# Cross-attention and a mixture of experts on one core: a new hand-over between the two phases

## Chip, core and metric

The kernel runs on one NeuronCore of one Trainium2 chip (trn2). The metric is the device time of one execution in microseconds (us), less is better. Five engines work side by side and are tied together by semaphores: PE (TensorE, matrix products), ACT (ScalarE), DVE (VectorE), POOL (GpSimd) and SP (SyncE, which here only issues transfers). DMA transfers run beside them.

## The reference, cut to what matters

A batch of 8 sequences of 256 tokens, 256 wide, goes through two blocks, each behind a layer normalisation and with a residual. The first is cross-attention (16 query heads of 64, 4 key heads, rotary embedding, a relative position bias, a mask); the second a layer of 8 experts, of which each token takes the two with the largest router logits.

```python
x = x + xattn(layernorm(x), ctx, Wq, Wk, Wv, Wo, rel_pos_bias, mask)   # heads' outputs @ Wo at its end
xt = layernorm(x).reshape(2048, 256)
logits = silu(xt @ rw1 + rb1) @ rw2 + rb2
idx = top_k(logits, 2)
w = softmax(logits where chosen, else -inf)
h = silu(einsum('nd,edh->enh', xt, we1) + be1)          # 8 experts, 1024 hidden
eo = einsum('enh,ehd->end', h, we2) + be2
x = x + xt + einsum('ne,end->nd', w, eo)
```

## The kernel before

The program has two blocks of code with a barrier of all five engines between them: attention with the router, and the experts. Each engine runs its own list of instructions, written out by hand; nothing reorders them at run time, so an instruction that waits holds up all behind it on its engine.

**Attention.** The Python loop of `body` goes over the 8 batches. A batch has four groups of four heads. PE makes the scores (`scores`, L459), DVE adds the bias and takes the minimum (`score_tiles`, L951), ACT takes the exponential (L716), PE turns the result (`turn_p`, L470), ACT copies it to PT (`pt_out`, L724), PE weighs the values with it (`weigh_v`, L480), DVE divides by the sum (`normalise_o`, ON, L963), PE turns ON (`turn_o`, L493), ACT copies it to OT (`heads_out`, L735). When all four groups of a batch stand in OT, `project_out` (L504) multiplies them with Wo, in 16 products of 256 columns, which the trace shows as 32 instructions. The steps of three batches are interleaved: while batch b goes through the scores, batch b + 1 is projected, and batch b - 1 goes through what follows its last group: last turn O3, projection Y, residual and statistics on DVE (`residual` L976 and L980, then a chain of small operations to the normalised rows, L1032), turn LXT (L515), router Z (L526, tanh and copy on ACT in `gate`, product on DVE L1049), logits LG (L537), choice, and the count of earlier tokens of each expert (CNT, L549 to L552). From that, `slots` (L1093 to L1104) makes the row numbers at which the tokens' rows lie in `xs_dram`, grouped by expert, and POOL writes them there (`scatter`, L1369, four indirect DMAs per batch). Three PSUM banks `X` serve all the small jobs in turn, numbered by `Window`, `Prologue` and `Epilogue`; S (three banks) holds scores and PV (two) the weighed values.

For the last batch nothing is left to interleave: after the eighth `body` its O3, Y, LXT, Z, LG and CNT follow each other in an epilogue, with every wait in the open. Then PE adds up the tokens of each expert (L681), DVE computes tables from them (L1246 to L1327): which expert has how many tiles of 256 rows, and where each starts (`start`).

**The weights of the experts.** Products run in fp32r, so each weight is split in a high part (a copy on ACT, `round_w1` L1518 and `round_w2` L1522) and a rest (a subtraction on DVE, `rest_of_w1` L1594 and `rest_of_w2` L1599). Expert e uses buffer e % 2. The raw weights of experts 0 and 1 are loaded on SP's queue near the end of attention into the room of the bias tables (`load_w1` L200, `load_w2` L203), behind two loads of biases. All splitting stands in the second block.

**The barrier and the experts.** POOL waits until all rows are scattered (`pool.wait_ge(scat, 64 * B)`) and all engines pass the barrier. SP then reads the first entry of `start` and loads the first 256 rows to `xs` (L1455, L1457). Per tile, PE turns the rows (`turn_x`, L1472), ACT and DVE split them (xh, xl), PE makes the hidden product (`hidden`, L1483, 48 instructions), ACT applies silu (L1554), DVE splits that (hh L1572, hl L1574), and PE makes the second product (`expert_out`, L1494 and L1496); DVE takes it out and weights it (`rows_out`, L1582 to L1589) and POOL adds it to the output (L1636). Ahead of each expert's tiles ACT reads the tile range from registers, issues the loads for later experts, then splits W1 of expert e + 1 and W2 of expert e. Expert 0 has three tiles here, expert 1 one, expert 2 five.

## Time and profile before

| | |
|---|---|
| time, median of 3 runs | 814.8 us (814.63 to 814.97) |
| the profiled execution's own time | 808.76 us |
| its span, first to last instruction | 806.8 us |
| busy: PE, DVE, ACT, POOL | 718.2, 514.3, 396.8, 330.0 us |
| mean granted TensorE clock | 0.952 of full speed |
| last batch's own work | about 500 to 543 us |
| second block starts | 546.6 us |
| first product of an expert | 552.9 us |

The profiled execution is one run under the profiler and has its own time; its span leaves out what lies around the first and last instruction. A window row gives, for a stretch of the span, busy time and count of instructions of PE, of PE's weight loads (PEld), DVE, ACT and POOL, then the TensorE clock granted (1.00 is 2.4 GHz, 0.50 is 1.2 GHz), the busy share of the DMA engines and GB/s. A timeline row gives the start, the duration from the first to the last of the instructions that it merges, engine, line, operation, output and inputs, and in brackets how long the engine stood idle before it and what ended that.

### The profile page before, as it was taken

The page shows a single profiled execution, that of the slowest core. Times are in us where ns is not written, and L with a number is a line of the kernel's source. Part 1 is how long each engine was busy: PE and PEld are TensorE (multiplying, and loading weights), DVE is VectorE, ACT ScalarE, POOL GpSimd, SP SyncE. Part 2 cuts the span into 40 slices and gives each one's busy share as a digit, 9 for nine tenths or more (in the row PEclk, how much of TensorE's full clock was granted, in tenths as well). Part 3 has the DMA queues.
Part 4 walks back from the last instruction along what each step waited for, and adds up shares of the span by engine and source line. Part 5 has one row for each costly group of instructions (what it writes and reads, how often), then busy time and mean ns, then how long its engine had stood idle before and what let it go on. Part 6 is the DMA issues. An engine that isn't in the chain of part 4 may idle for free. (4 is left out here: it accounts for less than half of the span.)

```text
span 806.8 us, 15085 instructions
## 1 busy us (share of the span) xinstructions
PE 718.2 (89%) x4914; PEld 628.7 (78%) x4914; DVE 514.3 (64%) x1705; ACT 396.8 (49%) x817; POOL 330.0 (41%) x223
## 2 busy tenths in 40 slices
PE   3859999999999999999999999535989998899994
PEld 1556987987987987987977989424989997889993
DVE  2876666567567567557657544345678667887663
ACT  1444754754655655655645655015264445654431
POOL 0734715555455465465465450210323332133323
PEclk9869999999999999999999999856999999999997
DMA  8999500010010010000000006202244226642221
GB/s 282 347 335 335 161 15 0 15 41 1 14 41 3 13 40 15 2 26 15 8 21 14 14 15 221 89 32 79 40 131 143 39 46 188 193 100 38 45 47 13
DMA packets 54237, 64.93 MB, mean 80 GB/s; under 512 B 4224, under 2 KB 50464, under 8 KB 54048
## 3 DMA queue, kind: packets, MB, share of 16 engines
q1 hardware_dynamic: 36912, 39.93, 16.1%
q0 software_dynamic: 7296, 8.47, 6.1%
q10 hardware_dynamic: 9968, 15.76, 5.7%
q8 instruction: 33, 0.54, 0.3%
q14 instruction: 28, 0.23, 0.1%
HBM read 34.12 MB, written 31.07 MB: 81 GB/s over the span
## 5 line engine op out<-in xcount | busy, mean ns | idle before, releaser
L1339 POOL TENSOR_TENSOR bmask<-tb,negm_b 128x1024 f32<-128x1024 f32 x64 | 149.8, 2368 | 5.8 <-DVE nmin L951 5.6
L1636 POOL DMA_INDIRECT out_y<-eo,tok x40 | 70.1, 1752 | 189.9 <-DVE eo L1589 183.8
L716 ACT ACTIVATE tp<-tp,nmin 128x256 f32<-128x256 f32 x256 | 113.0, 503 | 49.8 <-DVE nmin L951 49.8
L480 PEld LDWEIGHTS bank<-V,PT 128*128 128x128 f32 x1024 | 123.7, 192 | 7.5 <-issue 7.1
L480 PE MATMUL bank<-V,PT 128*128 128x65 f32 x1024 | 127.6, 272 | 0.4 <-ACT PT L724 0.3
L1494 PE MATMUL bank<-W2hl,hh 128*128 128x512 f32 x304 | 112.6, 410 | 9.9 <-DVE hl L1574 9.9
L1554 ACT ACTIVATE h<-bank,b1p 128x256 f32<-128x256 f32 x152 | 70.9, 474 | 101.8 <-PE bank L1483 101.8
L724 ACT ACTIVATE PT<-bank 128x512 f32<-128x512 f32 x128 | 73.6, 590 | 53.7 <-PE bank L470 53.7
L951 DVE CUSTOM_DVE_ANT_0 tp<-bank,bmask 128x256 f32<-128x256 f32 x256 | 93.4, 419 | 9.7 <-PE bank L459 7.2
L1347 POOL TENSOR_TENSOR qhl<-qr,qhl 128x512 fp32r<-128x512 f32 x32 | 40.7, 1273 | 133.2 <-ACT qhl L698 133.2
L1483 PE MATMUL bank<-xh,W1h 128*128 128x256 f32 x304 | 86.6, 285 | 2.6 <-DVE xl L1566 1.5
L459 PE MATMUL bank<-KT,QT 128*128 128x256 f32 x512 | 82.6, 307 | 7.0 <-DVE nmin L951 4.7
L1496 PE MATMUL bank<-W2hl,hl 128*128 128x256 f32 x304 | 86.8, 286 | 0.0
L1483 PE MATMUL bank<-xh,W1l 128*128 128x256 f32 x304 | 86.0, 283 | 0.0
L1483 PE MATMUL bank<-xl,W1h 128*128 128x256 f32 x304 | 86.0, 283 | 0.0
L459 PEld LDWEIGHTS bank<-KT,QT 128*128 128x128 f32 x512 | 69.4, 201 | 12.6 <-DVE nmin L951 8.0
L1494 PEld LDWEIGHTS bank<-W2hl,hh 128*128 128x128 f32 x304 | 58.7, 193 | 25.0 <-DVE hl L1574 11.4
L470 PE MATMUL bank<-consts,tp 128*128 128x128 f32 x512 | 73.6, 277 | 0.2 <-DVE kr L937 0.2
L1369 POOL DMA_INDIRECT xs_dram<-row,slot x32 | 31.4, 981 | 100.6 <-issue 85.8
L405 PE MATMUL bank<-wq,xnT 128*128 128x512 f32 x128 | 62.3, 613 | 5.1 <-ACT xnT L694 4.6
L470 PEld LDWEIGHTS bank<-consts,tp 128*128 128x128 f32 x512 | 58.8, 144 | 6.8 <-issue 4.2
L1483 PEld LDWEIGHTS bank<-xh,W1h 128*128 128x128 f32 x304 | 58.2, 192 | 4.5 <-DVE xl L1566 1.9
(175 smaller groups left out, 1287.5 us busy)
## 6 DMA issues: line engine op xcount, KB each, us to landing
xs_dram<-pad SPq DMA_DIRECT2D x8, 2340.0 KB, 20.6
tb<-in_we ACTq DMA_DIRECT2D x6, 1024.0 KB, 6.8
bmask<-in_we ACTq DMA_DIRECT2D x6, 1024.0 KB, 6.2
xs<-xs_dram SPq DMA_DIRECT2D x20, 260.0 KB, 2.7
tb<-sym_dram ACTq DMA_DIRECT2D x1, 3072.0 KB, 20.9
cb<-in_ctx SPq DMA_DIRECT2D x8, 256.0 KB, 4.3
out_y<-x SPq DMA_DIRECT2D x8, 256.0 KB, 2.2
tb<-in_we SPq DMA_DIRECT2D x2, 1024.0 KB, 10.0
```

Source lines behind the costliest of these rows:

```text
L459: last = pe.matmul(S[i % len(S)][:, qt * N:(qt + 1) * N], QT[:, GROUPS * g + i, qt * P:(qt + 1) * P], KT[:, hl, g, :], start=hl == 0, stop ...
L470: last = pe.transpose(bk[:, j * P:(j + 1) * P], tp[:, g % 2, 4 * hp + j, kc * P:(kc + 1) * P], ident[:])
L480: last = pe.matmul(PV[hp][:, j * (D + 1):(j + 1) * (D + 1)], PT[:, u, j * P:(j + 1) * P], V[:, p, kc, g, :], start=kc == 0 and j == 0, sto ...
L716: act.activation(tp[:, g % 2, j, :], tp[:, g % 2, j, :], ACT.Exp, bias=nmin[:, g % 2, j:j + 1], scale=-1.0).then_inc(ex, 1)
L724: act.activation(PT[:, u, :], bk[:], ACT.Copy).then_inc(done, 1)
L951: dve.tensor_tensor_reduce(out=tp[:, g % 2, j, :], in0=S[i % len(S)][:, qt * N:(qt + 1) * N], in1=bmask[:, g % 2, i, qt, :], scale=1.0, sc ...
L1339: last = pool.tensor_tensor(bmask[:, g % 2, :, qt, :], tb[:, heads, shift:shift + N][:, :, ::-1], negm_b[:, p, :].unsqueeze(1).broadcast_t ...
L1483: last = pe.matmul(HB[k % len(HB)][:, 0:TILE], w[:, p, d, k * P:(k + 1) * P], x[:, d, :], start=n == 0, stop=n == len(products) - 1)
L1494: pe.matmul(EO[s][:], hh[:, k, s * P:(s + 1) * P], W2hl[:, p, k].rearrange("p a n -> p (a n)"), start=k == 0, stop=k == HH - 1, skip_group ...
L1496: last = pe.matmul(EO[s][:, 0:DM], hl[:, k, s * P:(s + 1) * P], W2hl[:, p, k, 0, :], start=False, stop=k == HH - 1, skip_group_check=True)
L1554: act.activation(h[:, k, :], HB[k % len(HB)][:, 0:TILE], ACT.Silu, bias=b1p[:, e % 2, k:k + 1]).then_inc(h_ready, 1)
L1636: pool.indirect_dma_start(out=out_rows, out_offset=bass.IndirectOffsetOnAxis(ap=tok[:, s:s + 1], axis=0), in_=eo[:, s, :], in_offset=None, ...
```

## The change

It concerns the end of attention, the barrier and the first two experts. The order of the eight `body` calls stays, except for the last.

1. **Room.** One buffer `arena` holds attention's qhl, kdup, KT and QT, and later the split weights: W2 of expert 0 where qhl was, W1 of expert 0 where kdup and KT were, W1 of expert 1 where QT was. `xs` takes the place of xn. The second W2 buffer stays in the second block.
2. **Weights during attention.** In the last `body` ACT makes the high parts of W1 and W2 of expert 0 between the O2 copy and the last PT copy, and DVE the rests ahead of `weights` and `slots` of batch 6. In the epilogue ACT makes the high part of W1 of expert 1 behind the O3 copy, and DVE the rest behind the normalised rows. In the second block expert 0 then splits only W2 of expert 1, and expert 1 only W1 of expert 2.
3. **Last projection.** For the last batch PE multiplies the first six of the eight 128-row pieces of OT ahead of O3, each half of the tokens in a bank of its own (S[0] and the bank of Y); the last two pieces follow O3, first for one half, then for the other, and DVE takes residual and statistics half by half.
4. **Router of the last batch.** Z too lies in two banks (S[1] and its own); ACT and DVE handle each half by itself, and the result goes to cT.
5. **Count.** For the last batch DVE no longer adds Mh to Macc; PE adds up Macc and the two Mh in three products right behind CNT.
6. **First rows.** SP waits for `tables` and for all scattered rows and loads the first 256 rows ahead of the barrier; POOL's own wait for the scatter goes.

```diff
+EPILOGUE = ["Y", "O3", "LXT", "Z", "LG", "CNT"]
@@ SP, end of the first block
                 store_oi(B - 1)
                 sp.wait_ge(st_oi, 16 * B)
+                sp.wait_ge(tables, 1)
+                sp.wait_ge(scat, 64 * B)
+                load_rows(sp, 0).then_inc(ld_xs, 16)
@@ PE, epilogue
-                turn_o(epi, "O3", B - 1, 3)
-                project_out(epi, B - 1, 1)
+                bk, y_done, left, count = job(epi, "Y")
+                pe.wait_ge(left, count)
+                def last_outputs(pairs, qt):
+                    for c in pairs:
+                        last = pe.matmul((S[0], bk)[qt][:, 0:DM], OT[:, c, qt * P:(qt + 1) * P], wo[:, c, :],
+                                         start=c == 0, stop=c == HC - 1, skip_group_check=True)
+                    return last
+                pe.wait_ge(*emptied(Window(B - 1, True, False), "O2"))
+                pe.wait_ge(ttr, 32 * B)
+                for qt in range(TT):
+                    last_outputs(range(HC - 2), qt)
+                turn_o(epi, "O3", B - 1, 3)
+                pe.wait_ge(*emptied(epi, "O3"))
+                last_outputs(range(HC - 2, HC), 0).then_inc(y_half, 1)
+                last_outputs(range(HC - 2, HC), 1).then_inc(y_done, 1)
...
-                pe.wait_ge(slot_ready, B)
-                pe.wait_ge(macc_ready, 1)
-                pe.matmul(PV[0][:, 0:E], ones[:], Macc[:], start=True, stop=True).then_inc(counted, 1)
+                for n, (every, chosen) in enumerate(((ones[:], Macc[:]), (ones[:], Mh[:, 0, :]), (ones[:], Mh[:, 1, :]))):
+                    last = pe.matmul(PV[0][:, 0:E], every, chosen, start=n == 0, stop=n == 2)
+                last.then_inc(counted, 1)
@@ ACT, last body and epilogue
                     heads_out(win, "O2", 2)
+                    if not a:
+                        round_w1(act, 0)
+                        round_w2(act, 0)
...
                     pt_out(win, b, 3, 3)
...
+                heads_out(epi, "O3", 3)
+                round_w1(act, 1)
+                xt_out(epi)
+                bk, done, came = result(epi, "Z")
+                for c, there in enumerate(((z_half, 1), came)):
+                    act.wait_ge(*there)
+                    act.activation(sg[:, c * M:(c + 1) * M], (S[1], bk)[c][:, 0:M], ACT.Tanh,
+                                   bias=rb1h[:, c:c + 1], scale=0.5).then_inc(z_tanh, 1)
...
@@ DVE, last body and epilogue
+                    if not a:
+                        rest_of_w1(dve, 0)
+                        rest_of_w2(dve, 0)
                     if c:
                         weights(b - 1, 1 - p)
                         slots(win, b - 1, 1 - p)
...
+                dve.wait_ge(scat, 64 * (B - 1))
+                bk, done, came = result(epi, "Y")
+                for qt, there in enumerate(((y_half, 1), came)):
+                    dve.wait_ge(*there)
+                    dve.tensor_tensor(x2[:, qt, :], (S[0], bk)[qt][:, 0:DM], xa[:, TT * (B - 1) + qt, :], ALU.add).then_inc(
+                        nstep if qt == 0 else done, 1)
...
                 normal_rows(B - 1)
-                router_silu(epi, B - 1)
+                rest_of_w1(dve, 1)
...
@@ POOL
                 scatter(B - 1, 1)
-                pool.wait_ge(scat, 64 * B)
@@ ACT, experts (DVE alike)
-                    if e == 0:
-                        round_w2(0)
-                    if e + 1 < E:
-                        round_w1(e + 1)
-                    if e > 0:
-                        round_w2(e)
+                    if 0 < e < E - 1:
+                        round_w1(act, e + 1)
+                    if e != 1:
+                        round_w2(act, max(e, 1))
```

What this moves shows in the order of the instructions. On ACT, at the end of the last `body`, the order before was this (OT is the O2 copy, then the O3 copy; PT the last copy for `weigh_v`; dd the exponential of the token weights):

```order
L735 ACTIVATE OT<-bank 128x512 [waits full0]
L724 ACTIVATE PT<-bank 128x512 [waits pv,full1]
L751 ACTIVATE dd<-dd 128x2 [waits d_ready]
L735 ACTIVATE OT<-bank 128x512 [waits full0]
L729 ACTIVATE xtT<-bank 128x512 [waits full2]
```

and now it is this (tb and bmask are the rooms into which the raw weights of experts 0 and 1 are loaded):

```order
L795 ACTIVATE OT<-bank 128x512 [waits full0]
L217 ACTIVATE arena<-tb 128x1024 [waits ld_w1_0]
L217 ACTIVATE arena<-tb 128x1024
L221 ACTIVATE arena<-tb 128x8x256 [waits ld_w2_0]
L784 ACTIVATE PT<-bank 128x512 [waits pv,full1]
L811 ACTIVATE dd<-dd 128x2 [waits d_ready]
L795 ACTIVATE OT<-bank 128x512 [waits full1]
L217 ACTIVATE arena<-bmask 128x1024 [waits ld_w1_1]
L217 ACTIVATE arena<-bmask 128x1024
L789 ACTIVATE xtT<-bank 128x512 [waits full2]
```

Three copies, two of them with a wait for a load, now stand ahead of the last PT copy and of dd, and two ahead of the xtT copy. On DVE at the same place (Mh is the choice of batch 6, the dd and row operations are `weights`, pos to slot are `slots` of batch 6, ON the last division of batch 7, x the residual):

```order
L1147 TENSOR_TENSOR Mh<-oh 128x16 [waits dstep]
L226 TENSOR_TENSOR arena<-tb,arena 128x1024 [waits w1_hi] x2
L231 TENSOR_TENSOR arena<-tb,arena 128x8x256 [waits w2_hi]
L1153 TENSOR_SCALAR dd<-dd 128x2 [waits row1_ready,d_exp]
...
L1164 TENSOR_TENSOR pos<-bank,consts 128x16 [waits full2]
...
L1173 CAST slot<-slotf 128x4 [waits dstep]
...
L1034 TENSOR_TENSOR ON<-bank,rl 128x2x2x64 [waits dstep]
L1307 TENSOR_TENSOR x<-bank,xa 128x256 [waits scat,y_half,row1_ready,st_oi]
L1314 BN_STATS st<-x 128x6 [waits nstep]
L1307 TENSOR_TENSOR x<-bank,xa 128x256 [waits full0]
```

The three arena operations are new there; slots, last ON and residual stand behind them. The residual is in halves, and the wait for the earlier scatter (scat) is on the first half. On PE the last batch's order is now this (V,PT is the last `weigh_v`, ON the O3 turn):

```order
L516 MATMUL bank<-V,PT 128x65 [waits free1]
L516 MATMUL bank<-V,PT 128x65 x3
L713 MATMUL bank<-wo,OT 128x256 [waits ttr,free0]
L713 MATMUL bank<-wo,OT 128x256 x11
L529 MATMUL bank<-consts,ON 128x128 [waits pvf,free1]
L529 MATMUL bank<-consts,ON 128x128 x3
L713 MATMUL bank<-wo,OT 128x256 [waits free1]
L713 MATMUL bank<-wo,OT 128x256 x3
```

Twelve of the 16 products with wo have moved ahead of the O3 turn; all 16 stood behind it.

## Rows read from the trace of the kernel before

**Rows 1.** Timeline of PE, 499 to 606 us: start, us, what, [idle <-ended by].

```profile
503.30 1.08 PE L480 MATMUL bank<-V,PT 128*128 128x65 f32 x8
...
507.42 8.59 PE L504 MATMUL bank<-wo,OT 128*128 128x256 f32 x32 [0.78 <-ACT OT L735]
...
550.28 1.11 PE L1472 MATMUL bank<-consts,xs 128*128 128x128 f32 x4 [12.91 <-DMA xs<-xs_dram]
...
558.90 0.39 PE L1483 MATMUL bank<-xh,W1h 128*128 128x256 f32 x1 [0.58 <-ACT h L1554]
...
564.99 0.79 PE L1494 MATMUL bank<-W2hl,hh 128*128 128x512 f32 x1 [2.55 <-DVE hl L1574]
...
604.56 0.50 PE L1494 MATMUL bank<-W2hl,hh 128*128 128x512 f32 x1 [2.17 <-DVE hl L1574]
```

**Rows 2.** Windows of the core (columns under the heading on time and profile).

```profile
507.40:510.60 3.20, 3.18 (x8) 2.62 (x9) 0.00 (x0) 0.00 (x0) 2.06 (x3) 0.54 0.33 118
...
564.90:568.60 3.70, 3.61 (x11) 3.10 (x12) 3.60 (x9) 0.00 (x0) 3.35 (x2) 0.54 0.02 0
...
600.00:610.00 10.00, 7.83 (x43) 6.82 (x42) 8.58 (x19) 5.98 (x9) 3.41 (x2) 0.83 0.49 145
...
670.00:680.00 10.00, 7.58 (x60) 7.01 (x58) 8.69 (x14) 7.30 (x13) 0.91 (x1) 1.00 0.61 220
```

**Rows 3.** Timeline of ACT.

```profile
500.68 0.60 ACT L724 ACTIVATE PT<-bank 128x512 f32<-128x512 f32 x1 [0.64 <-PE bank L470]
...
527.45 0.84 ACT L743 ACTIVATE sg<-bank,rb1h 128x256 f32<-128x256 f32 x2 [3.94 <-PE bank L526]
...
528.32 0.63 ACT L747 ACTIVATE sg<-sg 128x512 f32<-128x512 f32 x1
...
546.64 2.00 ACT L1518 ACTIVATE W1h<-tb 128x1024 fp32r<-128x1024 f32 x2 [12.56 <-PEq L208]
...
554.68 1.91 ACT L1522 ACTIVATE W2hl<-tb 128x2048 fp32r<-128x2048 f32 x1 [1.10 <-issue]
...
608.49 1.90 ACT L1522 ACTIVATE W2hl<-tb 128x2048 fp32r<-128x2048 f32 x1
```

**Rows 4.** Timeline of SP's queue: the load of W2, expert 0.

```profile
491.82 0.47 SPq L203 DMA_DIRECT2D tb<-in_we  x1
```

**Rows 5.** DMA issues: KB each, us to landing (second row: all 32, median).

```profile
tb<-in_we SPq DMA_DIRECT2D x1, 1024.0 KB, 11.5
...
xs_dram<-row,slot POOLq DMA_INDIRECT x32, 2.7
```

**Rows 6.** Timeline of DVE.

```profile
504.21 0.17 DVE L1102 CAST slot<-slotf 128x4 uint32<-128x4 f32 x1
...
516.87 0.75 DVE L980 BATCH_NORM_STATS2 st<-x 128x6 f32<-128x256 f32 x2
...
529.06 0.88 DVE L1049 SCALAR_TENSOR_TENSOR xtT<-bank,rb,sg 128x256 f32<-128x256 f32 x2 [7.41 <-ACT sg L747]
...
543.00 0.19 DVE L1327 SCALAR_TENSOR_TENSOR start<-consts,tp 128x25 int32<-128x25 f32 x1
...
556.62 2.29 DVE L1599 TENSOR_TENSOR W2hl<-tb,W2hl 128x2048 fp32r<-128x2048 f32 x1 [3.80 <-ACT W2hl L1522]
...
558.83 2.35 DVE L1594 TENSOR_TENSOR W1l<-bmask,W1h 128x1024 fp32r<-128x1024 f32 x2
...
563.79 0.42 DVE L1572 CAST hh<-h 128x512 fp32r<-128x512 f32 x1
```

**Rows 7.** Timeline of POOL: last pieces of the scatters of batches 6 and 7.

```profile
509.11 0.96 POOL L1369 DMA_INDIRECT xs_dram<-row,slot  x1 [0.30 <-issue]
...
540.95 0.97 POOL L1369 DMA_INDIRECT xs_dram<-row,slot  x1 [0.30 <-issue]
```

**Rows 8.** Chain that ended last: start, us, what.

```profile
547.60 2.64 DMA xs<-xs_dram
...
618.05 0.30 PE bank L1494
```

More of the change, by code:

```diff
@@ L1102, in slots @@
                     dve.tensor_copy(slot[:], slotf[:]).then_inc(slot_ready, 1)
-                    for tt in range(TT):
+                    for tt in range(TT if pb < B - 1 else 0):
                         dve.tensor_tensor(Macc[:], Macc[:], Mh[:, tt, :], ALU.add).then_inc(dstep, 1)
@@ L1226, in _ @@
                 normalise_o(B - 1, 3)
-                residual(epi, B - 1, 1)
+                dve.wait_ge(st_oi, 16 * (B - 1))
+                dve.wait_ge(row1_ready, B - 1)
+                dve.wait_ge(scat, 64 * (B - 1))
[4 more added lines that the diff above has]
+                        nstep if qt == 0 else done, 1)
+                    if qt == 0:
+                        chain.next()
+                        dve.wait_ge(nstep, chain.k)
+                    else:
+                        dve.wait_ge(*emptied(epi, "Y"))
+                    dve.bn_stats(st2[:, qt, :], x2[:, qt, :]).then_inc(nstep, 1)
+                    chain.next()
                 spread()
@@ L1232, in _ @@
                 normal_rows(B - 1)
-                router_silu(epi, B - 1)
+                rest_of_w1(dve, 1)
+                bk, done, came = result(epi, "Z")
+                for c in range(DC):
+                    dve.wait_ge(z_tanh, 2 * (B - 1) + 2 * c + 2)
+                    last = dve.scalar_tensor_tensor(out=cT[:, c, :], in0=(S[1], bk)[c][:, 0:M], scalar=rb1[:, c:c + 1],
+                                                    in1=sg[:, c * M:(c + 1) * M], op0=ALU.add, op1=ALU.mult)
+                last.then_inc(done, 1)
                 choose(epi, B - 1)
@@ L1514, in _ @@
             def _(act):
-                def round_w1(e):
-                    act.wait_ge(ld_w1[e % 2], 16 * (e // 2 + 1))
-                    for c in range(DC):
-                        act.activation(W1h[:, e % 2, c, :], W1s[e % 2][:, c, :], ACT.Copy).then_inc(w1_hi, 1)
-                def round_w2(e):
-                    act.wait_ge(ld_w2[e % 2], 16 * (e // 2 + 1))
-                    act.activation(W2hl[:, e % 2, :, 0, :], W2s[e % 2], ACT.Copy).then_inc(w2_hi, 1)
                 def rows_high(i):
```

99 lines of the change are left out of this document (55 added, 44 removed).

## Prediction

> **What bounds the kernel now.** I read the timeline of PE first. From 503.30, when PE weighs the last values, to its first expert product it does little: the last projection takes 507.42 to 516.01, and its longest gap, 12.9 us, ends at 550.28, when the first rows land [rows 1]. This hand-over is one chain of short steps over all engines, so what counts there is which wait ends last, not who is busy. Then the windows: in the first 3.2 us of the projection TensorE ran at 1.2 GHz almost throughout (0.54 on average) and got 8 instructions done [rows 2]; the other 24 of its 32 took the remaining 5.4 us, most of them at 2.4 GHz. One projection instruction so costs 0.40 us at the low level and 0.22 at the high one. Then ACT, the loads, DVE, POOL and SP in the same stretch [rows 3 to 8]; last the switches of experts, where PE again waits for DVE (564.99, 604.56 [rows 1]).
>
> **Part A, the last turn (weights split early, projection split): +0.6 us.** The change puts the copy of W2 of expert 0 on ACT ahead of the last PT copy (the one of 500.68, 0.60 us [rows 3]), and its subtraction on DVE ahead of the slots of batch 6 and of the last ON. That load is issued at 491.82 [rows 4] and lands 11.5 us later [rows 5], at 503.3, so ACT now stands for it while PT, and behind PT the last weighing on PE, wait. Two chains follow from 503.3.
> On DVE: copy of W2 on ACT 1.91 [rows 3], subtraction 2.29 [rows 6], with hand-offs to 507.6; then weights and slots of batch 6, some 1.5 us without their present waits, so the slot numbers come at 509.1 instead of 504.4 [rows 6]. POOL's scatter ended 7.4 us after them (its last piece issued at 509.11 [rows 7] and took the usual 2.7 [rows 5]), so it now ends at 516.5. The first half of the residual still waits for that scatter. Today the wait is hidden: the scatter has landed at 511.8 and the projection ends at 516.0. Now it binds.
> On PE: PT at 505.8, weighing 1.08 to 506.9, then 24 of the projection's 32 instructions. I give them 3.2 us at the low level, as they had before [rows 2], so 7.2 us, to 514.1; turning 0.6, ACT's copy with its hand-offs 0.8, four more instructions 0.9: first half at 516.4, second at 517.3. Both chains arrive together, at 516.4 and 516.5.
> DVE then adds and takes statistics half by half, four operations of some 0.45 us, to about 518.2; today the statistics end at 517.6 (516.87 and 0.75 [rows 6]). Bounds: +0.5 (the scatter's chain alone) and +4.6 (all instructions, turn and halves at the low level). I take +0.6, where the two chains meet. So what the split projection saves is eaten by the weights placed ahead of it.
>
> **Part B, the router in halves: -0.9.** After the last product came two tanh (0.84) and one copy of 512 (0.63) on ACT [rows 3] and two products on DVE (0.88 [rows 6]), 2.5 us with hand-offs. Now one tanh, one half copy and one product are left behind it: 0.42, 0.42, 0.45 and two hand-offs of 0.1, 1.5 us. Bounds -0.6 and -1.1. The W1 work of expert 1 goes into idle time: ACT's 2.0 into its wait for the transposed rows, DVE's 2.35 into the 7.4 us it stands before the router's product [rows 6]; without that cover it would cost at most 2.35.
>
> **Part C, the count: 0.** Two additions and one hand-over leave DVE, two small products join PE; the tables, ready at 543.2 [rows 6], come some 0.6 earlier. But the last scatter, issued at 540.95 [rows 7], lands at 543.65, and the end of the block waits for it. With the tables earlier, it is late next, so this gains nothing.
>
> **Part D, first rows ahead of the barrier: -2.2.** Today the scatter lands at 543.65, the first work after the block switch starts 3.0 us later (ACT at 546.64 [rows 3]), SP issues at 547.60, 0.97 us after the switch, and the rows land 2.64 later, at 550.24 [rows 8]. Now SP needs the same 0.97, and 0.4 for the issue itself, before it arrives: it issues at 544.7, the rows land at 547.3, SP arrives at 545.1, and if the switch again takes 3.0 from the last arrival, PE starts at 548.1, 2.2 earlier than 550.28. What the 3.0 us are made of no row shows. If they are POOL's own waking, the switch no longer binds and the gain is 2.9; if SP sees the scatter 0.9 late, as POOL sees the slots (504.4 to 505.3, when its first piece starts), it is 1.3.
> The Trainium skill ("Runtime: NRT & Kernel Launch", section on instruction fetch mechanics) says that a taken branch to code outside the prefetched pages stops an engine until that code is fetched. By that rule the 3.0 us belong to the switch itself, are paid after whoever arrives last, and the sum stays as it is; were the switch free after SP's arrival, the sum would be 0.7 lower. No run here shows yet which holds.
>
> **Part E, expert 0: -4.0.** Out of its first tile go two W1 copies on ACT (2.00 a pair [rows 3]) and two subtractions on DVE (2.35 [rows 6]); the W2 pair stays, now for expert 1. DVE's first hh, today at 563.79 behind W1l (558.83 to 561.18) and 2.6 of output rows [rows 6], comes 2.3 earlier, and so does the second product, today at 564.99 after 2.55 idle. The hidden product also ends some 0.6 earlier, since its stall of 0.58 for ACT at 558.90 goes [rows 1], and PE's gap shrinks to 0.9. After today's gap PE ran 3.7 us at 0.54 [rows 2], a loss of 1.7; after 0.9 I expect none. Together -4.0; if the clock still falls, -2.3; with an earlier rise of the clock in the hidden product -4.6. The tiles that follow are bound by PE and keep it.
>
> **Part F, experts 1 and 2: -1.0.** Expert 1 loses its W2 pair (1.9 on ACT, 2.3 on DVE): its second product comes 2.5 earlier than 604.56, and without a fall of the clock (0.83 over 600 to 610 today, a loss of 1.7 [rows 2]), so its tile ends 4.2 earlier. But expert 1 has one tile, and the copies of the next switch hang on ACT's reading of registers after that tile's rows, which moves by some 0.5 only (the same stall for ACT): W2 of expert 2, copied at 608.49 today [rows 3], is copied at 608.0. Then subtraction, output rows 2.6, hh and hl 1.15: its second product, bound by PE at 618.05 today [rows 8], comes at 616.0, with PE idle 2.3 us before it. Gaps of 2.55 and 2.17 us were followed by the low clock [rows 1, 2], but from 670 to 680, with PE idle for 2.4 in all, it stayed at 1.00 [rows 2]. So -2.0 without a fall, -0.3 with one; I take -1.0.
>
> **Sum:** 0.6 - 0.9 + 0 - 2.2 - 4.0 - 1.0 = -7.5 us. The profiled execution took 808.76 (its span 806.8), 6.0 below the median of 814.8; the same difference on the median gives 807.3. About 0.2% (1.6 us) is what a measurement of this kernel can tell from no change.
>
> **Rivals.**
> Late weights (slower). Everything in A starts at the landing of W2: A is that landing minus 502.7. Without A the other parts save 8.1, so the kernel gets slower by over 1.6 only if the load lands after 512.4, 20.6 us after its issue; just beyond, 816.5. For it: the load stands in a queue with four others of its size, and already takes 11.5 [rows 5]. Against: its issue, its queue and its neighbours stay as they are. 6%.
> The clock stays low in the loop: E -2.3, F 0, total -4.8, 810.0. For it: the low clock behind both gaps [rows 2]. Against: the gap in E shrinks to 0.9. 18%.
> Low clock in the last turn as well: A +4.6 with E -2.3, F 0: -0.8, 814.0. For it: PE now stands 2.5 us just before the early projection. Against: the clock rose within 3.2 us there. 7%.
> The projection pays in full: were W2 there at 500, PE would go through from 504.4, and DVE would end 2.6 earlier than today: A -2.6, 804.0. Against: the landing at 503.3. 5%.
> The early load does nothing (the change does not do what it says): if the switch takes 5.2 instead of 3.0 after SP's arrival, D is 0, 809.5. Against: nothing but SP's load stands newly ahead of it. 4%.
> The forecast keeps 60%.
>
> **How the numbers follow.** The forecast's own bounds are 804.3 to 809.5. The range, 804.3 to 811.5, adds the low clock in the loop and the useless load with their own spread; left out are late weights, the low clock in the turn and the full payment, 18%. Faster by over 0.2%: 60 + 18 + 5 + 4 = 87%. Within 0.2%: 7%. Slower: 6%.
>
> **What would show it.** A: an ACT copy of W2 starting at about 503.3, PT behind it at 505.3; the scatter of batch 6 landing near 516.5, and DVE's first residual half waiting for it rather than for PE. B: 1.5 us from the last router product to the logits. D: PE's first transpose 4.4 us after the last scatter's landing, not 6.6, and the rows landed before the switch ends. E: PE idle 0.9 before the first second product, clock 1.00 behind it. F: almost no gap at expert 1, one of 2.3 at expert 2. I am wrong if the residual does not wait for the scatter, if W2 lands before 500, or if the first tile of expert 0 is not at least 2.3 shorter.

## The result and the profile after

The changed kernel took **801.69 us** (median of four runs, 800.62 to 803.58) against 814.71 (809.44 to 814.97) before: ratio 0.9869, 95% interval 0.9838 to 0.99, so 13.0 us faster. The forecast was 807.3, and its range ended below at 804.3. The profiled execution took 802.51 (span 800.6). Its span is only 6.2 us shorter than that of the one profiled before: why the medians show 13.0 and these two spans 6.2 is what the first experiments are for.

PE's timeline of the changed kernel, at the places that answer to [rows 1] (start, duration, line, and in brackets the idle time before it with what ended it; rows between them are left out, here and below at each `...`):

```profile
507.17 1.31 PE L516 MATMUL bank<-V,PT 128*128 128x65 f32 x8 [1.39 <-ACT PT L784]
508.28 6.92 PE L713 MATMUL bank<-wo,OT 128*128 128x256 f32 x24
...
516.32 1.99 PE L713 MATMUL bank<-wo,OT 128*128 128x256 f32 x8 [0.69 <-ACT OT L795]
...
523.57 1.09 PE L551 MATMUL bank<-consts,row 128*128 128x128 f32 x4 [5.25 <-DVE row L1103]
...
530.49 1.03 PE L573 MATMUL bank<-rw,cT 128*128 128x8 f32 x8 [1.62 <-DVE cT L1325]
...
547.73 1.11 PE L1554 MATMUL bank<-consts,xs 128*128 128x128 f32 x4 [10.78 <-DMA xs<-xs_dram]
...
560.17 0.50 PE L1576 MATMUL bank<-arena,hh 128*128 128x512 f32 x1 [1.09 <-DVE hl L1644]
...
610.13 0.64 PE L1576 MATMUL bank<-arena,hh 128*128 128x512 f32 x1 [2.56 <-DVE hl L1644]
```

PE now waits for PT before the last weighing, then puts 24 of the projection's 32 instructions behind it and 8 after the turn. The wait for the first rows fell from 12.91 to 10.78, the one at expert 0's second product from 2.55 to 1.09. The gap at expert 1 is gone (0.06), and one of 2.56 stands at expert 2, whose first second product took 7.43 us, against 5.91 before.

The other engines, ACT, DVE and POOL in turn, for [rows 3, 6, 7]:

```profile
504.72 1.91 ACT L221 ACTIVATE arena<-tb 128x2048 fp32r<-128x2048 f32 x1 [0.45 <-DMA tb<-in_we]
506.54 0.58 ACT L784 ACTIVATE PT<-bank 128x512 f32<-128x512 f32 x1
...
506.67 2.29 DVE L231 TENSOR_TENSOR arena<-tb,arena 128x2048 fp32r<-128x2048 f32 x1 [0.94 <-ACT arena L221]
...
510.14 0.17 DVE L1173 CAST slot<-slotf 128x4 uint32<-128x4 f32 x1
...
517.73 0.42 DVE L1307 TENSOR_TENSOR x<-bank,xa 128x256 f32<-128x256 f32 x1 [5.92 <-DMA xs_dram<-row,slot]
...
518.97 0.43 DVE L1314 BATCH_NORM_STATS2 st<-x 128x6 f32<-128x256 f32 x1
...
542.37 0.19 DVE L1420 SCALAR_TENSOR_TENSOR start<-consts,tp 128x25 int32<-128x25 f32 x1
...
545.75 0.06 DVE L1661 MEMSET meta<- 128x2 f32 x1 [3.19 <-PEq L241]
...
515.04 0.96 POOL L1462 DMA_INDIRECT xs_dram<-row,slot  x1 [0.30 <-issue]
...
541.24 1.14 POOL L1462 DMA_INDIRECT xs_dram<-row,slot  x1 [0.30 <-issue]
```

And its chain of waits (start, duration, what), for [rows 8]:

```profile
494.16 10.54 DMA tb<-in_we
...
515.04 2.49 DMA xs_dram<-row,slot
...
541.24 2.62 DMA xs_dram<-row,slot
...
544.87 2.81 DMA xs<-xs_dram
```

The chain of step A is there link by link: W2 lands (494.16 + 10.54 = 504.70), ACT copies it, PT stands behind it; on DVE the slots come after the subtraction, and the residual waits 5.92 us for the scatter that lands at 517.5. The second half of the projection ends at 518.31, when DVE is about to need it (518.53), so both chains meet, as forecast.

To compare executions I cut each trace into stages: at PE's first transposes of each batch's rows (the turn LXT), at DVE's first logits after the last of them, at the first transposes of the experts' rows, and at the ends of second products. Each number is the time from the event of the row above to that of its own row. The third row is called turn to turn below, from the turn of batch 6's rows to that of batch 7's:

| from, to (us) | before, traces 1, 2 | before, traces 3, 4 | changed, four traces |
|---|---|---|---|
| batch 1's turn of rows to batch 5's | 238.2, 238.2 | 241.0, 241.0 | 241.0 to 241.1 |
| to batch 6's | 49.7, 49.7 | 48.9, 48.9 | 48.9 (all) |
| to batch 7's (A) | 32.5, 32.5 | 33.7, 33.9 | 31.6 to 32.0 |
| to the logits (B) | 9.5, 9.5 | 10.2, 10.2 | 8.0, 8.0, 8.3, 9.1 |
| to the first rows' turn (C, D) | 19.0, 19.0 | 19.2, 18.8 | 16.0 to 16.3 |
| to the end of expert 0's first tile (E) | 22.1, 22.1 | 22.1, 22.2 | 18.4, 18.4, 18.4, 19.9 |
| to the end of expert 2's first tile (F) | 51.4, 51.8 | 51.5, 51.3 | 51.4 to 51.5 |
| to the last product | 171.3, 172.4 | 172.5, 171.3 | 171.3 to 171.7 |
| span | 806.8, 809.0 | 811.5, 810.5 | 800.6, 800.7, 800.2, 803.6 |

(Trace 1 is the one shown ahead of the prediction, trace 2 is of b_same, 3 and 4 are of b_trace2 and b_trace3, all below. The span also holds what lies ahead of batch 1's turn and behind the last product.)

### The profile page after: what moved, and what is told of

The parts are those of the page before. It is cut to its first block, busy times and chain, and to the rows that moved or that the text cites. A ratio compares the mean times of both kernels' runs of the same rounds, so it can differ in the third digit from the quotient of the medians.

```text
span 800.6 us, 15088 instructions
## 1 busy us (share of the span) xinstructions
PE 718.6 (90%) x4918; PEld 629.0 (79%) x4918; DVE 514.1 (64%) x1704; ACT 397.5 (50%) x818; POOL 332.7 (42%) x223
## 4 chain that ended last, share of the span: by engine, by line
PE 61%; DVE 16%; issue 8%; DMA 5%; ACT 4%; POOL 2%; ACTq 1%; DVEq 1%; SPq 1%; POOLq 0%
PE bank L516 10%; PE bank L1565 8%; PE bank L441 7%; PE bank L1576 6%; PE bank L540 6%; PE bank L495 5%; PE bank L506 5%; PE bank L1578 3%; DVE tp L1022 2%; DMA out_y<-eo,tok 2%; PE bank L451 2%; PE bank L562 1%; PE bank L529 1%; DMA tb<-in_we 1%; PE bank L462 1%
## 5 line engine op out<-in xcount | busy, mean ns | idle before, releaser
L1565 PE MATMUL bank<-xh,arena 128*128 128x256 f32 x608 | 112.5, 284 | 1.7 <-DVE xl L1636 1.5
L1565 PEld LDWEIGHTS bank<-xh,arena 128*128 128x128 f32 x608 | 96.1, 192 | 3.1 <-DVE xl L1636 1.9
L1440 POOL TENSOR_TENSOR arena<-qr,arena 128x512 fp32r<-128x512 f32 x32 | 41.3, 1290 | 135.7 <-ACT arena L758 135.7
L495 PE MATMUL bank<-arena 128*128 128x256 f32 x512 | 82.7, 306 | 8.1 <-DVE nmin L1022 5.8
L1565 PE MATMUL bank<-xl,arena 128*128 128x256 f32 x304 | 86.0, 283 | 0.0
L495 PEld LDWEIGHTS bank<-arena 128*128 128x128 f32 x512 | 69.1, 199 | 13.9 <-DVE nmin L1022 9.3
L1462 POOL DMA_INDIRECT xs_dram<-row,slot x32 | 31.6, 987 | 100.8 <-issue 82.3
L1576 PE MATMUL bank<-arena,hh 128*128 128x512 f32 x160 | 59.3, 410 | 5.5 <-DVE hl L1644 5.5
L1565 PEld LDWEIGHTS bank<-xl,arena 128*128 128x128 f32 x304 | 58.3, 192 | 0.0
L1576 PE MATMUL bank<-W2hl,hh 128*128 128x512 f32 x144 | 51.9, 403 | 3.9 <-DVE hl L1644 3.8
L1644 DVE TENSOR_TENSOR hl<-h,hh 128x512 fp32r<-128x512 f32 x76 | 52.6, 693 | 2.6
```

The source lines that it names most:

```text
L495: last = pe.matmul(S[i % len(S)][:, qt * N:(qt + 1) * N], QT[:, GROUPS * g + i, qt * P:(qt + 1) * P], KT[:, hl, g, :], start=hl == 0, stop ...
L1565: last = pe.matmul(HB[k % len(HB)][:, 0:TILE], w[p][:, d, k * P:(k + 1) * P], x[:, d, :], start=n == 0, stop=n == len(products) - 1)
L1576: pe.matmul(EO[s][:], hh[:, k, s * P:(s + 1) * P], W2hl[p][:, k].rearrange("p a n -> p (a n)"), start=k == 0, stop=k == HH - 1, skip_group ...
```

## The experiments

**How long does the kernel before take?** b_same, b_trace2 and b_trace3 are that kernel unchanged, a_same, a_trace2 and a_trace3 the changed one unchanged.

b_same: 

> The kernel before, unchanged. It was timed at 814.8 us and profiled at 808.76, and the changed kernel's trace shows only 8.5 us of gain from the hand-over on where the medians differ by 13.0. Theory 1: the missing 4 to 6 us are a second level of the kernel before, made of stretches that have nothing to do with the hand-over (short falls of the granted clock in the attention, some 1.5 us each): then its runs fall near 809 and near 815, and a trace at the upper level is longer in the attention (the projection of the seventh batch later than 472.6), not behind it. Theory 2: the upper level is a longer hand-over or expert stage: then that projection stands at 472.6 and the time is lost after it. Theory 3: it belongs to the chip or the moment, and all runs of one call agree within 1 us.

It ran from 807.0 to 814.74 (median 812.59); the kernel before beside it from 808.38 to 815.27 (812.66). So no two levels but a spread of 8 us on one chip: theory 3 falls. Its trace (span 809.0) has the attention of trace 1; behind expert 2's first tile it takes 1.1 us more. Both traces so far are of shorter executions; the next two runs are for longer ones.

b_trace2: 

> The kernel before once more, for a trace of another execution: its 20 other runs lie between 807.0 and 815.3, and the two traces so far (spans 806.8 and 809.0) are both of the lower half. Theory A: what a longer execution has more are falls of the granted clock of some 1.5 us each: behind the gaps at the switches to experts 3 and 5 (as in the second trace, 2.9 us more there), and two in the attention near 221 and 282 us, where the four traces of changed kernels all have them and the two of the kernel before have none. Then a trace with a span over 811 has both attention falls, 241.1 instead of 238.2 us from the first to the sixth turn of the normalised rows. Theory B: the attention is as in the two traces, and the time is in the first 120 us (transfers).

b_trace3: 

> As the run before it: the same kernel, a third trace of its own. Span 806 to 809 with an attention of 238.2 us, or 811 to 813.5 with 241.1 (theory A); or a long span with 238.2 (theory B).

813.45 and 812.49 us, spans 811.5 and 810.5. Windows of trace 1, then of b_trace2 (window and length, each engine's busy time, granted clock, DMA share, GB/s):

```profile
220.00:230.00 10.00, 9.85 (x76) 8.62 (x76) 6.53 (x31) 5.85 (x14) 7.03 (x6) 1.00 0.29 83
280.00:290.00 10.00, 10.00 (x75) 8.60 (x75) 6.43 (x31) 6.14 (x15) 7.30 (x6) 1.00 0.27 79
460.00:470.00 10.00, 8.96 (x67) 8.50 (x66) 4.61 (x22) 5.94 (x13) 8.83 (x7) 0.87 0.16 55
```

```profile
220.00:230.00 10.00, 9.85 (x63) 8.71 (x63) 6.49 (x30) 5.23 (x12) 7.59 (x6) 0.83 0.26 82
280.00:290.00 10.00, 10.00 (x65) 8.99 (x66) 6.18 (x31) 4.12 (x9) 6.47 (x6) 0.83 0.23 79
460.00:470.00 10.00, 8.61 (x73) 8.08 (x73) 5.51 (x29) 5.41 (x13) 6.60 (x6) 1.00 0.16 55
```

PE is as busy in the first two of these windows in both, yet in the second trace TensorE falls to 1.2 GHz in each of them, which costs 2.8 us in the table (241.0 against 238.2), 1.4 each; in the first trace it falls at 460 instead. All three falls come right behind a batch's count of earlier tokens (CNT, products of 8 columns); behind the counts of other batches in these stretches the clock stays up. In b_trace2 the scores behind such a count, from 281.66 on, take 2.91 us, in trace 1 the same scores, from 280.80 on, 1.67. Call the course of trace 1 the short one and that of b_trace2 the long one. In the long one the hand-over is longer too, in the instructions behind PE's waits (b_trace2; [rows 1] have the projection at 8.59, and in trace 1 the turn of ON took 0.63 and the logits 1.16):

```profile
507.45 1.09 PE L493 MATMUL bank<-consts,ON 128*128 128x128 f32 x4 [1.63 <-DVE ON L963]
...
509.31 9.32 PE L504 MATMUL bank<-wo,OT 128*128 128x256 f32 x32 [0.78 <-ACT OT L735]
...
532.70 1.85 PE L537 MATMUL bank<-rw,xtT 128*128 128x8 f32 x8 [2.67 <-DVE xtT L1049]
```

Theory A is borne out for the attention, though b_trace3 has the long course at a span of 810.5, below the 811 that I had set for it, and no falls at experts 3 and 5. What I had not written: in the two traces of the long course stages A and B are 1.3 and 0.7 us longer.

layout is the kernel before with the new places in memory alone (shortened):

```
+ arena = sb("arena", [P, 12288], F32R); xs = sb("xs", [P, SUB, ROW])
- qhl, kdup, QT, KT, xn, W1h, W1l, W2hl, xs = own tensors
+ qhl, kdup, KT, QT, W1h, W1l, W2hl[0] = parts of arena; xn = part of xs
```

> The kernel before with nothing but the new places in memory: Q, K and their transposes in the arena that later holds the split weights, the normalised rows in the tile of the first rows; no instruction moves. If the places make the clock fall near 221 and 282 us, the attention of this trace takes 241.1 us between the two turns and the median is 1 to 3 us above the kernel before. If the fall comes by chance or from the moved code, it is within 1 us of the kernel before, and the attention takes 238.2 or 241.1 as in the traces of that.

814.46 median against 813.35 (ratio 1.0015, 0.9993 to 1.0036); its trace has the short course (238.25). The places cost nothing that can be told, and one trace doesn't show them to bring the long course.

a_same: 

> The changed kernel, unchanged. By theory 1 its median is 8 to 9 us below the lower level of the kernel before (800 to 801), and its profile's span follows the number of short falls of the clock in the attention: with two of them 800.6 as before, with none 797 to 798. By theory 2 the change also removes a stage of the upper level, and the medians differ by 13 on this chip too.

803.03 against 812.66 (ratio 0.9886, 0.9853 to 0.9919): 9.6 us side by side, neither 8 to 9 nor 13.

a_trace2: 

> The changed kernel, for another trace. In the long course (241.1 us between the second and the sixth turn of rows) it should again take 31.8 to 32.0 to the next turn, 24.0 to 24.2 to the first rows, and a span of 800 to 803.5 by how many switches of experts have a low clock. In the short course (238.2) by its stages 2 us less, 798 to 801: then it stands 8 to 9 below the kernel before's short executions. If only long courses come, the change itself brings the long course more often.

a_trace3: 

> As the run before it, a third trace of the changed kernel's own executions: 238.2 or 241.1 us between the second and sixth turn of rows, and the stages behind it as said there.

802.11 and 805.45, both in the long course by its length; in a_trace3 the two falls stand in the windows 340:350 and 400:410 (0.83 each) and not at 220 and 280. a_trace3 is 3.4 us longer in span than a_trace2. Of these, 0.8 are in the stage to the logits, where the clock stayed low, and 1.5 at expert 0, where it fell; the rest is spread over other stages:

```profile
531.09 1.84 PE L573 MATMUL bank<-rw,cT 128*128 128x8 f32 x8 [1.62 <-DVE cT L1325]
...
561.72 0.50 PE L1576 MATMUL bank<-arena,hh 128*128 128x512 f32 x1 [1.82 <-DVE hl L1644]
```

Over all runs of this study the kernel before has a median of 813.2 (65 runs, 807.0 to 816.2), the changed one 802.5 (12 runs, 800.6 to 805.5): 10.7 us. Side by side on one chip it was 13.0 and 9.6.

**Step A.** w_after_pt and projection_whole, on the changed kernel:

```
  heads_out(win, "O2", 2)
- if not a: round_w1(act, 0); round_w2(act, 0)
  batches(act, body)
+ round_w1(act, 0); round_w2(act, 0)
- if not a: rest_of_w1(dve, 0); rest_of_w2(dve, 0)
  normalise_o(B - 1, 3)
+ rest_of_w1(dve, 0); rest_of_w2(dve, 0)
```

> The changed kernel with the split of expert 0's weights moved behind the last PT copy on ACT and behind the last ON on DVE. My step A held that the split placed ahead of PT eats what the divided projection saves: PT waits for W2 (1.39 us idle on PE), the slots of batch 6 come after the subtraction, and the residual waits 5.9 us for that scatter. If so, PE goes from the weighing into the projection without the low clock, the statistics end some 2 us earlier, and the time is 1.8 to 2.8 us below the changed kernel of this call. Rival: DVE's split of the weights (4.65 us) now ends after the projection and the residual waits for it: no gain, or up to 1 us slower.

801.48 (800.28 to 804.1) beside the changed kernel's 803.03 (801.05 to 804.85), ranges that overlap; turn to turn takes 30.8 instead of 31.9. PE, DVE and POOL there:

```profile
504.93 1.08 PE L516 MATMUL bank<-V,PT 128*128 128x65 f32 x8
505.85 5.40 PE L713 MATMUL bank<-wo,OT 128*128 128x256 f32 x24
...
512.37 1.99 PE L713 MATMUL bank<-wo,OT 128*128 128x256 f32 x8 [0.69 <-ACT OT L795]
...
509.68 2.28 DVE L231 TENSOR_TENSOR arena<-tb,arena 128x2048 fp32r<-128x2048 f32 x1
515.88 0.42 DVE L1305 TENSOR_TENSOR x<-bank,xa 128x256 f32<-128x256 f32 x1 [3.92 <-DMA xs_dram<-row,slot]
...
508.21 1.25 POOL L1460 DMA_INDIRECT xs_dram<-row,slot  x1 [0.30 <-issue]
509.76 3.03 POOL L1460 DMA_INDIRECT xs_dram<-row,slot  x1 [0.30 <-issue]
513.10 0.96 POOL L1460 DMA_INDIRECT xs_dram<-row,slot  x1 [0.30 <-issue]
```

PE does what was expected: no idle, 24 instructions in 5.40 us at the high level instead of 6.92. But 1.1 was won, not 2. The rival isn't what held it back, as DVE stood idle for 3.92 us: the residual still waits for the scatter, whose third piece took POOL 3.03 us beside the subtraction of W2, instead of 0.96.

```
- EPILOGUE = ["Y", "O3", "LXT", ...]        + EPILOGUE = ["O3", "Y", "LXT", ...]
- PE: last_outputs(...) around turn_o       + turn_o(epi, "O3", B - 1, 3); project_out(epi, B - 1, 1)
- DVE: halves of x2 with y_half             + residual(epi, B - 1, 1)
```

> The changed kernel with the last projection in one piece behind the turned outputs, and the residual in one piece; the weights still split ahead of PT. From turn to turn of the last two batches' rows the changed kernel takes 31.96 us. My step A held that the weights cost what the split projection saves: then this run takes 34 to 36.5 (PT late by 4, the projection behind it, 8.6 to 9.4 us at the low clock). If the split projection saved nothing, as the residual waits for the scatter anyway, it stays at 32 (within 0.5).

807.7 in one run; turn to turn 37.9, 6.0 more than the changed kernel's mean of 31.9:

```profile
508.57 1.08 PE L529 MATMUL bank<-consts,ON 128*128 128x128 f32 x4 [2.80 <-DVE ON L1018]
...
510.43 10.07 PE L540 MATMUL bank<-wo,OT 128*128 128x256 f32 x32 [0.78 <-ACT OT L779]
```

So with the weights ahead of PT the divided projection, with its residual in halves, is worth 6.0, above the 34 to 36.5 that I had set for this run. Behind the longer wait the first 6 us of the projection run at 1.2 GHz (granted clock 0.50, 17 of the 32 instructions) and the rest at 2.4; it takes 10.07 us in all, and the whole of it stands behind the turn.

**Step B.** router_whole puts `router_hidden`, `gate` and `router_silu` back for the last batch.

> The changed kernel with the last router in one piece again (one bank, two tanh and one copy, two products), W1 of expert 1 split where the change has it. From the last turn of rows to the logits the kernel before took 9.48 us in its first trace and 10.2 in the traces of its long course, the changed one 7.98. My step B gave 0.9 (bounds 0.6 and 1.1). If it is the halves alone, this run takes 8.9 us (8.6 to 9.1); if TensorE's low clock in the logits (1.16 or 1.85 us there before, 1.03 now) also goes with the halves, 9.4 to 10.2.

9.60 from turn to logits, beside 7.96 to 9.12 in the changed kernel. With the halves the logits' products came after 1.62 idle and took 1.03 in three of four traces; whole, they came after 2.67 and took 1.51 here. So the halves give 1.05 of wait, and this execution lies in the second theory's range (9.4 to 10.2): the low clock in the logits mostly went with the halves, not always (1.84 in a_trace3). 803.0 us in all: the clock did not fall at expert 2 in this execution (gap 2.15 there), which gave 1.8 back.

**Step D.** pool_waits adds `pool.wait_ge(scat, 64 * B)` behind the last scatter; d_undone also moves the load back:

```
- sp.wait_ge(tables, 1); sp.wait_ge(scat, 64 * B); load_rows(sp, 0).then_inc(ld_xs, 16)    # block 1
+ load_rows(sp, 0).then_inc(ld_xs, 16)                                                   # block 2
+ pool.wait_ge(scat, 64 * B)
```

> The changed kernel with POOL's wait for the last scatter put back at the end of its first block; the first rows still load ahead of the barrier. In the kernel before the first work after the switch came 3.0 us after the scatter's landing, in the changed one 1.9 after it and 0.85 after SP's issue. If the 3.0 us were POOL's own waking, DVE's first work in the second block is back at 2.9 to 3.1 us after the landing; the rows land 3.8 after it as before, so PE's first turn and the time stay (within 0.3). If the 3.0 belong to the switch itself, paid after whoever arrives last, nothing changes against the changed kernel (1.9).

The last piece is issued at 541.49 and lands 2.61 later, at 544.10. DVE's first work behind the switch:

```profile
547.29 0.06 DVE L1662 MEMSET meta<- 128x2 f32 x1 [4.48 <-PEq L241]
```

That is 3.2 us after the landing, against 1.9 in the changed kernel (545.75 against 543.86). The first rows and the time stay (802.45 in one run), since those rows land later than the switch. So of the 3.0 of the kernel before at least 1.3 were POOL's way from that wait to the switch.

> The changed kernel with the first rows loaded behind the barrier again, and POOL's wait for the last scatter back in front of it. My step D: rows 2.2 us later at PE (bounds 1.3 and 2.9). By the run with POOL's wait, the switch then gives its first work 3.0 to 3.2 after the landing of the scatter, SP issues 0.95 later and the rows land 2.7 after that: 6.7 us from the landing to PE's first turn instead of 3.85 in the changed kernel, so 2.85 later. If SP's issue ahead of the barrier only moves the wait into the switch, less than 1.3.

808.82 in one run. From the logits to the first rows it takes 19.3 us, 3.2 more than the changed kernel's mean of 16.1 (2.85 was expected): the switch waits for POOL (first work at 548.77, again 3.2 after the landing), then SP issues, then the rows come. The rest of the longer time isn't stage D: later stages and the start were longer in this execution, by 1.1 us behind expert 2's first tile.

```profile
548.77 0.06 DVE L1660 MEMSET meta<- 128x2 f32 x1 [4.53 <-PEq L241]
...
552.59 1.11 PE L1553 MATMUL bank<-consts,xs 128*128 128x128 f32 x4 [13.95 <-DMA xs<-xs_dram]
```

**Steps E and F.** w1_in_loop and f_undone, on the changed kernel (DVE's side alike):

```
- heads_out(epi, "O3", 3); round_w1(act, 1)      + heads_out(epi, "O3", 3)
- if 0 < e < E - 1: round_w1(act, e + 1)         + if e < E - 1: round_w1(act, e + 1)
```

```
- if e != 1: round_w2(act, max(e, 1))            + if e > 0: round_w2(act, e)
```

> The changed kernel with W1 of expert 1 split in expert 0's first tile again (two ACT copies, two DVE subtractions of 2.35 us), ahead of the W2 pair. My step E said: the first second product waits for hh behind that subtraction, 2.3 us longer, and the gap of over 2 us is followed by the low clock, 1.7 more. So from the first turn to the end of the first second product it takes 22.1 us like the kernel before, not 18.4; about 3.7 to 4.0 longer, which stays to the end. Rival: the clock does not fall and it is 2.3 longer; or the time comes back at expert 1, as the gain there did at expert 2: 0.

Expert 0's first tile ends 20.3 us after its rows, against 18.4 in three of the changed kernel's traces: 1.9 longer, and the stages behind it take what they took (804.24 in one run). The first rival was right, in this execution: behind the gap the clock stayed up.

```profile
561.92 0.50 PE L1574 MATMUL bank<-arena,hh 128*128 128x512 f32 x1 [2.21 <-DVE hl L1642]
```

> The changed kernel with expert 1's W2 pair back in expert 1 (ACT copy and DVE subtraction), nothing of it in expert 0. My step F gave 1.0 us to moving it; the trace shows the 4.2 us won at expert 1 given back whole at expert 2 (its second product 2.6 us late and at the low clock). If the trace is right, undoing it costs 0 (within 0.3), and expert 0, now without a copy and a subtraction in its first tile, gains up to 1.1 us there (its second product's wait of 1.09): total 0 to -1.1. By the forecast's step it is 1.0 slower.

803.08 median against 803.03: no difference in six runs each. In the trace, expert 0's first tile takes 17.0 instead of 18.4, and from there to the end of expert 2's first it takes 51.5 as before. From the end of expert 0's first tile to the end of expert 1's it takes 39.5 us, against 35.4 in the changed kernel. So the 4.1 us that W2's copy and subtraction cost in expert 1 come back at expert 2, whose second product then starts with no gap (0.01), and step F is worth nothing. The 1.3 of expert 0 don't show in the medians; the trace has low clock behind the switches to experts 3 and 5 (second products of 7.46 and 7.28 us instead of 5.9), where the changed kernel's four have none. Whether this version has such falls more often, one trace doesn't show.

**A version that is faster than both.** best and best2 are one kernel: the edits of w_after_pt and f_undone, with one more:

```
- rest_of_w2(dve, 0)          # behind normalise_o(B - 1, 3)
+ rest_of_w2(dve, 0)          # behind the tables, the last work of DVE in block 1
```

> The changed kernel with expert 0's weight split behind the last PT copy and the last ON, of which W2's subtraction goes behind the tables (DVE stands there 3.2 us for the block's end), and with expert 1's W2 pair back in expert 1. In the run with the whole split behind ON the residual waited for DVE, and the first rows came only 0.8 us earlier; without W2's 2.29 us there the residual should follow the projection, 2 us earlier, so the first rows come 2.5 to 3 us earlier than in the changed kernel, counted from the last batch's turn of rows. Undoing the pair gave 1.27 in its trace. Together 3.5 to 4.5 below the changed kernel, 797.5 to 799.5 by the runs. Rival: the scatter of the last batch, not the residual, sets the first rows (POOL's chain): then only the router's part counts, and it is 1 to 2.

799.21 (796.6 to 800.76) against 813.35, ratio 0.9826 (0.9794 to 0.9858). Turn to turn takes 28.6, and the residual now waits for PE:

```profile
507.90 5.40 PE L713 MATMUL bank<-wo,OT 128*128 128x256 f32 x24
...
515.69 0.42 DVE L1304 TENSOR_TENSOR x<-bank,xa 128x256 f32<-128x256 f32 x1 [3.88 <-PE bank L713]
...
540.47 2.28 DVE L231 TENSOR_TENSOR arena<-tb,arena 128x2048 fp32r<-128x2048 f32 x1
...
543.75 0.06 DVE L1659 MEMSET meta<- 128x2 f32 x1 [0.99 <-PEq L241]
```

> The version with expert 0's weight split behind PT and ON, its W2 subtraction behind the tables and expert 1's pair in expert 1, timed again beside the kernel before: a median of 797.5 to 800.5, a ratio of 0.980 to 0.986, and in its trace 28.5 to 28.8 us from turn to turn of the last rows (31.96 in the changed kernel, 33.8 in the long executions of the kernel before).

798.27 (792.84 to 799.65) against 812.91, ratio 0.98 (0.9769 to 0.983); turn to turn 29.0. Over both, the median of 11 runs is 798.8, 3.7 below the changed kernel's 802.5.

## Why the prediction was wrong

**The step that failed is the sum's last sentence, "the same difference on the median gives 807.3"**, and below it the sizes of A first, then of B, D, E and F. I took the 6 us between the profiled execution and the median of three for something that the change leaves alone. In the traces 4.3 of it are the difference between trace 1 and the long course, and some 2 of these 4.3 lie in A and B, the very stages that the change shortens. Of the 5.6 us between 807.3 and 801.7, 1.6 are the median of three (814.8, where 65 runs have 813.2), 0.8 the four runs of the result (801.7, where 12 have 802.5), and 3.2 the change: 10.7 between those medians, not 7.5. By the stages (means of the traces in the table):

| term | forecast | against the short course | against the long course |
|---|---|---|---|
| A, last turn | +0.6 | -0.7 | -1.9 |
| B, router | -0.9 | -1.1 | -1.8 |
| C and D, first rows | -2.2 | -2.9 | -2.9 |
| E, expert 0 | -4.0 | -3.4 | -3.4 |
| F, experts 1 and 2 | -1.0 | -0.1 | +0.1 |
| rest of the loop | 0 | -0.4 | -0.5 |
| sum (added before rounding) | -7.5 | -8.6 | -10.5 |

The long course's sum comes near what the medians show, 10.7. That the runs behind the medians mostly take the long course is inferred from their times (median 813.2, where the two traces of the long course took 813.45 and 812.49 and the three of the short one, layout's among them, 808.76 to 810.8); their stages are not on record. The largest miss is A, 2.5 us; B, D and the rest of the loop add 0.9, 0.7 and 0.5 to it, and E and F take 0.6 and 1.1 back. In the rest of the loop the change moves nothing; two of the four traces of the kernel before have low clock behind the switches to experts 3 and 5, none of the changed kernel's four. Trace against trace, 806.8 to 800.6, shows only 6.2 since there a short course stands beside a long one: 2.1 us of attention (241.1 + 48.9 against 238.2 + 49.7), and 0.2 ahead of it, eat into 8.5.

A. The mechanism held, every link of it; the size did not, and it fell below my bound of +0.5. W2 landed 10.54 after its issue and not 11.5: 1.0. The change did not do that: in the other traces of the kernel before the load took 10.3 to 10.5 too, so the 11.5 of [rows 5] was trace 1 alone. Most of the rest is the kernel before in its long course, where turn and projection behind PE's wait take 1.2 more (1.09 and 9.32 against 0.63 and 8.59); the division takes most instructions out of that place. I had priced the low clock by one execution's 8.59. That weights ahead of PT cost what the division saves is only half true: w_after_pt and best show their price, 1.1 and 3.1; the division, by projection_whole, is worth 6.0. The rival nearest to the result, "the projection pays in full" (804.0), did not come either: its condition, W2 there at 500, was not met, and the residual waited for the scatter.

B. My 1.0 between the last product and the logits' products came as worked out (2.67 idle before, 1.62 now). Left out was the clock behind that wait: the logits took 1.16 or 1.85 before and mostly take 1.03 now.

C was right: the tables came 0.9 earlier against the logits, and the scatter set the end.

D. The gain is my upper bound, 2.9, and the runs agree with the reason given for it there, POOL's own way to the switch: with POOL waiting, the first work came 3.0 to 3.2 after the landing in the kernel before, in pool_waits and in d_undone. What POOL does in that time no row shows. SP issues 1.0 after the landing, as forecast, and the first work comes 0.9 after that, not 3.0. The Trainium skill ("Runtime: NRT & Kernel Launch", section on instruction fetch mechanics) says that a taken branch out of the prefetched pages stalls for the fetch; I had drawn from it that the 3.0 follow whoever arrives last. The 0.9 do not agree with that reading, and pool_waits moved it by 1.3 with a wait alone.

E. -3.7 in three traces, with the clock up; -2.2 in a_trace3, where it fell. Of the rival "the clock stays low in the loop", the part on E thus came in one of four traces, the part on F in all four; the mean of E is 3.4.

F. The copies of expert 2 moved by what I said (0.5), the gap there was 2.56 instead of 2.3, and the clock fell behind it, so the loss that [rows 2] have at expert 1 moved to expert 2. I had taken a middle value; my own lower case, -0.3, was the nearer one, and both gaps of [rows 1] (2.55 and 2.17) had been followed by the fall. router_whole, with no fall behind 2.15, shows the upper case. b_trace3, the kernel before, shows the same in small: there the clock stayed up at expert 1, a gap of 1.39 came at expert 2, and the stage took 51.3 all the same.

Not settled: whether the change brings the long course more often. The changed kernel's four traces have it, and so have all eight of variants that keep the divided projection; of the six with the projection whole (the four of the kernel before, layout and projection_whole) four have the short course. That is uneven for chance. But the attention up to there runs the same instructions in all of them, the kernel before shows both courses, the changed kernel two places for its falls (220 and 280, or 340 and 400), and no run here shows how the one could act on the other.

## What to carry to other kernels

Before a profiled execution is set against a median, find out what the other executions do: take two or three traces of the same kernel, cut them into stages, and price each term in the executions that make up the median. Where two chains of waits end at the same time (A here), shortening one of them gives little; the version that moved W2's work to where its engine stands idle anyway took 3.1 more. Work moved out of one switch can come back at the next: follow it to the first place where PE no longer waits.

## What the runs showed of the hardware

TensorE's granted clock differed between executions of one kernel in places where PE had been as busy as in the others: 1.4 us at each of two places in the attention, both right behind PE's count of the tokens. From 150 to 470 us all 18 traces show this: the granted clock falls there only behind one count near 458 us (short course), or behind two, near 219 and 280 us or, in a_trace3 and best2, near 339 and 400 us (long course). What decides between them no run shows. Behind PE's gaps at the experts' switches it also differed: after 2.15 us at expert 3 it stayed up in trace 1 (second product 5.91 us), after 2.18 it fell in b_same (7.40).

POOL's work took longer beside DVE's long subtractions. In the changed kernel its addition on the last rows took 3.30 us beside two of them, against 1.26 in the kernel before (at 521.74), where DVE stood idle then:

```profile
523.51 3.30 POOL L1452 TENSOR_TENSOR x<-x,row 128x512 f32<-128x512 f32 x1 [7.50 <-DVE row L1103]
523.34 2.35 DVE L226 TENSOR_TENSOR arena<-bmask,arena 128x1024 fp32r<-128x1024 f32 x2
```

The Trainium skill ("SBUF — State Buffer", section on SBUF's two separate sides) says that DVE, in an operation with two SBUF inputs, and a GpSimd operation that reads SBUF lock a pair of ports for a whole instruction, and the other blocks. The rows on the addition agree: it ends 1.12 us after the second subtraction and takes 2.0 more. The third piece of the scatter took 2.1 more in w_after_pt beside W2's subtraction, and 0.96 in best, where that subtraction stands elsewhere; the second piece, beside a subtraction of W1, took only 0.3 more in both.
